# The loop over units of a cross attention, written out on four engines

## The diff under test

The hardware loop goes: on TensorE, VectorE, ScalarE and GpSimd all 34 units are emitted one after the other, with the loop's variable put in as 0 and the unit's own number in its place, so that every count and index is a constant. The slots do the same work in the same order. SyncE's loop and the loops of the later stages stay.

```diff
         def over_slots(eng, slot):
 
-            for u0 in range(2):
-                for c in range(NC):
-                    slot(0, u0, c)
-            with eng.Fori(0, NU // 8 - 1) as i:
-                for u0 in range(2, 10):
-                    for c in range(NC):
-                        slot(i * 2, u0, c)
-            for u0 in range(NU - 6, NU + 2):
+            for u0 in range(NU + 2):
                 for c in range(NC):
                     slot(0, u0, c)
```

## What the kernel has to compute

```python
def _L0_xattn_ref(x, context, Wq, Wk, Wv, Wo):
    DIM = 256
    H = 16
    DH = 64
    INNER = H * DH
    SCALE = DH ** (-0.5)
    B, L, _ = x.shape
    R = context.shape[1]
    q = (x @ Wq).reshape(B, L, H, DH).transpose(0, 2, 1, 3)
    k = (context @ Wk).reshape(B, R, H, DH).transpose(0, 2, 1, 3)
    v = (context @ Wv).reshape(B, R, H, DH).transpose(0, 2, 1, 3)
    scores = jnp.einsum('bhld,bhrd->bhlr', q, k) * SCALE
    attn = jax.nn.softmax(scores, axis=-1)
    out = jnp.einsum('bhlr,bhrd->bhld', attn, v)
    out = out.transpose(0, 2, 1, 3).reshape(B, L, INNER)
    return out @ Wo

x = x + _L0_xattn_ref(_layernorm(x, axis=-1), ctx_1024, ...)
x = x + _L0_attn_ref(_layernorm(x, axis=-1), ...)
x = x + _L0_ffn_ref(_layernorm(x, axis=-1), ...)
```

## The kernel as it stood

| | before |
|---|---|
| median of 3 runs (lowest to highest) | 1642.75 us (1641.76 to 1647.71) |
| profiled execution: its time, its span | 1644.49 us, 1642.7 us |
| instructions | 27388 |
| TensorE busy | 1601.4 us, 97% |
| VectorE busy | 1191.7 us, 73% |
| ScalarE busy | 990.7 us, 60% |
| GpSimd busy | 946.7 us, 58% |
| instruction queues q8 and q14 | 1.18 MB and 0.53 MB |
| mean granted TensorE clock | 0.993 of full speed |

### One profiled run, no edit

The page is one execution under the profiler, slowest core; times in us unless marked ns, Lnnn a source line. Parts: engine busy times, 40 slices in busy tenths (PEclk is TensorE's granted clock), DMA queues, the critical chain, the costliest instruction groups (busy, mean ns, idle before and its releaser), DMA issues. The chain is left out here.

```text
span 1642.7 us, 27388 instructions
## 1 busy us (share of the span) xinstructions
PE 1601.4 (97%) x8976; PEld 1266.1 (77%) x8976; DVE 1191.7 (73%) x1734; ACT 990.7 (60%) x1675; POOL 946.7 (58%) x606
## 2 busy tenths in 40 slices
PE   7999999999999999999999999999999998879999
PEld 6787778777777787777877787778777775568888
DVE  4877777777677767777777777777787886675555
ACT  4666665666566666665667566656666663553332
POOL 3666575756575667575656666665666655451120
PEclk9999999999999999999999999999999998899999
DMA  6111110101020201011111111111111002001110
GB/s 225 47 40 42 40 43 22 60 21 61 12 71 11 70 12 41 31 49 35 49 33 41 42 39 43 39 43 39 43 40 42 20 1 74 29 1 58 39 38 26
DMA packets 59609, 70.13 MB, mean 43 GB/s; under 512 B 3776, under 2 KB 58320, under 8 KB 59472
## 3 DMA queue, kind: packets, MB, share of 16 engines
q1 hardware_dynamic: 59472, 68.42, 13.4%
HBM read 67.36 MB, written 1.05 MB: 42 GB/s over the span
## 5 line engine op out<-in xcount | busy, mean ns | idle before, releaser
L281 POOL TENSOR_TENSOR pT_lo<-pex,pT_hi 128x512 fp32r<-128x512 f32 (+1 forms) x416 | 598.2, 1449 | 247.8 <-ACT pT_hi L350 245.3
L344 ACT ACTIVATE sT<-ps_s 128x512 f32<-128x512 f32 (+1 forms) x416 | 247.5, 595 | 454.1 <-DVE smax L485 350.7
L448 DVE TENSOR_TENSOR acc<-acc,pex 128x512 f32<-128x512 f32 (+1 forms) x352 | 363.4, 1032 | 0.1
L568 PE MATMUL ps_s<-qk_hi,ctxT_hi 128*128 128x512 f32 (+1 forms) x832 | 339.3, 408 | 4.2 <-issue 3.0
L582 PE MATMUL ps_o<-pT_hi,ctx_hi 128*128 128x512 f32 (+1 forms) x832 | 333.4, 401 | 4.5 <-POOL pT_lo L281 3.3
L485 DVE TENSOR_TENSOR smax<-ps_s,smax 128x512 f32<-128x512 f32 (+1 forms) x352 | 241.0, 685 | 125.6 <-PE ps_s L568 122.8
L582 PE MATMUL ps_o<-pT_lo,ctx_hi 128*128 128x512 f32 (+1 forms) x832 | 329.6, 396 | 0.0
L568 PE MATMUL ps_s<-qk_lo,ctxT_hi 128*128 128x512 f32 (+1 forms) x832 | 329.1, 396 | 0.0
L568 PE MATMUL ps_s<-qk_hi,ctxT_lo 128*128 128x512 f32 (+1 forms) x832 | 328.1, 394 | 0.0
L582 PE MATMUL ps_o<-pT_hi,ctx_lo 128*128 128x512 f32 (+1 forms) x832 | 327.2, 393 | 0.0
L474 DVE TENSOR_TENSOR pex<-sT,ps_m 128x512 f32<-128x512 f32 (+1 forms) x416 | 277.2, 673 | 8.1 <-PE ps_m L607 6.6
(11 more groups left out here) (168 smaller groups left out, 1790.3 us busy)
## 6 DMA issues: line engine op xcount, KB each, us to landing
ctx_raw<-in_ctx_dram SPq DMA_DIRECT2D x64, 384.0 KB, 3.8
ctxT_raw<-in_ctxT_dram SPq DMA_DIRECT2D x48, 384.0 KB, 4.2
w_raw<-in_experts_dram SPq DMA_DIRECT2D x10, 768.0 KB, 4.7
ctxT_raw<-in_ctxT_dram SPq DMA_DIRECT2D x16, 449.0 KB, 3.7
ctx_raw<-in_ctx_dram SPq DMA_DIRECT2D x16, 65.0 KB
wq<-in_Wq_dram SPq DMA_DIRECT2D x2, 512.0 KB, 5.7
wkT<-in_WkT_dram SPq DMA_DIRECT2D x2, 512.0 KB, 6.6
wv<-in_Wv_dram SPq DMA_DIRECT2D x1, 1024.0 KB, 7.6
```

Of the source, the lines that this page charges most:

```text
L281: pool.tensor_tensor(pT_lo[0:w, m0 % NH_, :], pex[0:w, m0 % NP_, :], pT_hi[0:w, m0 % NH_, :].bitcast(F32), ALU.subtract).then_inc(lo_done, 1)
L344: act.activation(sT[0:w, c, :], ps_s[0:w, BANK[c], :], ACT.Copy).then_inc(s_ready, 1)
L448: dve.tensor_tensor(acc[0:wk, :], q, p, ALU.add).then_inc(acc_done, 1)
L568: last = pe.matmul(ps_s[0:w, BANK[c], :], a[:, t, keys(c)], b[:, u0 % 2, t, u0 // 2 % 2, :], start=t == 0 and k == 0, stop=t == KT - 1 and ...
```

## A guess before measuring

The prediction took TensorE to bound the cross attention: 1642.75 us less 3.0 us for two gaps at its jumps back and 0.5 us of waits for GpSimd gives 1639.2 us, range 1634.5 to 1644.5 us.

## Timing with the edit

About level: a run takes 0.17% less time than it did.

| | before | after |
|---|---|---|
| median of 20 runs (lowest to highest) | 1644.69 us (1641.51 to 1647.71) | 1642.21 us (1638.54 to 1643.79) |
| ratio after to before, 95% interval | | 0.9983 [0.9976, 0.9991] |
| profiled execution: its time, its span | 1644.49 us, 1642.7 us | 1643.59 us, 1641.7 us |

The change saves 2.5 us by the medians, and 1.5 to 3.9 us by the interval (0.0009 and 0.0024 of 1644.69): faster by 0.17%, clear of noise, and inside the half per cent either way to which the forecast gave a chance of 0.86. Of these 3.0 us, 1.9 are the starting point (the kernel before has 1644.69 us over 20 runs and had 1642.75 over the first three), and 1.0 is the saving (3.5 forecast, 2.5 measured).

The account below looks back on a forecast made before the run.

Parts of the forecast that it names:

- these 3.0 us: Whole kernel: the forecast 1639.2 us lies 3.0 us below the measured median.
- TensorE's two gaps at the jumps: Cross attention, end of the loop's first two passes: TensorE's two waits put down to issue go, 3.0 us together.
- The 0.5 us for waits on GpSimd: Cross attention: of TensorE's 3.3 us waiting for pT_lo, 0.5 us counted as possible jumps of the other engines.
- The counts in registers: Cross attention loop: register arithmetic in front of waits seems to cost TensorE nothing; 308 and 309 score matmuls against 309.
- The strongest way to be wrong: 16 newly written-out units: longer code lacks fetched instructions, 1.69 us each, 27 us, giving 1667 us; slower by over 0.5%: 0.08.

## Review

### Why the prediction was right

**The main cause: TensorE's jump back.** The kernel went from 1644.69 to 1642.21 us, 2.5 us less, because TensorE, which bounds the cross attention, no longer jumps back twice: by the traces that gave 3.49 us, and a later start of the program's first units took 1.52 us back. The forecast said that the path loses TensorE's two gaps at the jumps, 3.0 us by the trace's waits, and 0.5 us elsewhere. The first part held. Take the 32 units of the cross attention by the one place in each at which TensorE transposes the maxima: in the kernel before, it went from unit 9 to 10 in 44.57 us and from 17 to 18 in 44.20 us; in the kernel after both take 42.64 us, which is 1.93 + 1.56 = 3.49 us less, while all other steps from unit to unit agree within 0.05 us. With the loop kept on TensorE alone nothing was gained (1644.93 us against 1644.04 us of the kernel before, ratio 1.0002 [0.9992, 1.0012]), and with five jumps in place of two, on all four engines, the kernel took 1650.36 us.

**The gap was sized a little low.** The forecast took the idle time of the trace's rows (1.69 and 1.30 us). What the jump costs is the distance from the start of the last matmul before it to the start of the first behind it, less the 0.23 to 0.24 us that neighbouring matmuls are apart, because the ends of matmuls are modelled and run into the gap: 1.85 us (2.09 less 0.24) at the first jump. The first matmul behind the gap also holds the next one off for 0.33 us in place of 0.23 (416.16 to 416.49 us), which makes it 1.95 us, against the 1.93 us by which the step is longer.

**The 0.5 us for waits on GpSimd was wrong.** The forecast counted 0.5 us of TensorE's 3.3 us of waits for GpSimd's low part of the exponentials (pT_lo) as jumps of the other engines, without a row that showed it. They are 3.5 us after. That the total of 3.5 us forecast met the 3.49 us saved in the loop was luck: this term and the low size of the gaps cancelled.

**What the other engines' jumps cost was not in the sum.** In the kernel before they lie under TensorE's own jump. With TensorE alone written out, VectorE's jump stood for 2.13 us ahead of the reduction of the maxima, and the steps to units 11 and 19 grew by 0.76 and 0.70 us. So by the steps of these traces, of the 3.49 us about 2.0 come from writing out TensorE, and the other 1.5 only when the engines behind it are written out too; those alone bring nothing.

**The counts in registers cost TensorE nothing.** The loop computed its counts and tile indices from its register, and the forecast took this to cost TensorE nothing, from equal numbers of score matmuls in looped and written-out stretches of 168 us. The steps of the units confirm it more sharply: inside the loop, away from the jumps, they were 41.78 to 42.97 us with computed counts and 41.78 to 43.00 us with constants, although the kernel after executes 1766 fewer instructions.

**Straight code didn't hold the engines up.** The strongest way to be wrong, a gap of the jump's size in each newly written-out unit (1667 us), didn't come: no wait of TensorE is put down to issue after the change. The instructions brought in fell from 1.71 to 1.52 MB. Around the first jump there are fetches: from 412 to 418 us six instruction packets before, and none after, as the two views of DMA in that stretch show (before, then after):

```profile
DMA packets 6, 0.07 MB, mean 11 GB/s; under 512 B 0, under 2 KB 0, under 8 KB 0
...
q8 instruction: 2, 0.03, 2.8%
q14 instruction: 4, 0.03, 2.1%
```

```profile
DMA packets 0, 0.00 MB, mean 0 GB/s; under 512 B 0, under 2 KB 0, under 8 KB 0
```

But these packets do not fill the gap. The two on q8, the queue whose packets go with TensorE's loop, run from 413.15 to 414.47 us and from 416.56 to 417.93 us; the gap lies between them, from 414.47 to 416.16 us. At all nine jumps of TensorE in the three kernels that have them, one q8 packet ends within 0.4 us of the gap's start, the next begins 0.3 to 1.0 us after its end, and none moves in between. The Trainium skill's page "Runtime: NRT & Kernel Launch", in the section "Instruction fetch mechanics", says that fetching ahead is purely sequential, and that a taken branch to a place outside what is held forces a fetch before execution goes on. This case's traces agree in part: a jump of TensorE cost 1.56 to 1.93 us and has a fetch ahead of it, and straight code has no gap; but the gap of 1.69 us follows the landing of that packet. What fills the gap itself stays open.

**A missing term: the start, +1.5 us.** The forecast put the time ahead of the loop at no change. In all three traces of the changed kernel unit 1 came at 40.77 to 41.04 us, against 39.25 before, because the first small matmuls ran at half the pace for longer: TensorE's clock records begin, at full speed, at 10.4 us in the kernel before and at 15.2 to 16.5 us in these three. The net change at unit 32 is therefore -1.80 us (3.49 saved, 1.52 given back, and 0.17 lost in small differences over 31 steps), in accord with the 1.5 to 3.9 us of the timed runs. Why the clock rose later stays open.

### What to carry to other kernels

Here a jump back of a hardware loop cost TensorE 1.6 to 1.9 us, with a body of eight units as with one of four, and the body between jumps took the same time looped or written out. So count the jumps on the engine that bounds the stage, multiply, and compare with the run-to-run spread before writing anything out (here two jumps, 0.2%). Where all engines jump at the same place, their gaps lie on top of each other: writing out the engine that bounds the stage brought 2.0 of the 3.5 us, and writing out only those that follow it brought nothing. To compare two traces of a steady pipeline, take the starts of one instruction that comes once per unit: the steps between them agreed within 0.05 us from kernel to kernel and showed 1.93 us at the jump, which counts of matmuls in windows of 168 us did not.

### What the runs showed of the hardware that was not expected

**The pace of the first matmuls.** Sixteen small matmuls took 1.95 us in the three traces of the changed kernel, 1.89 us where TensorE alone was written out, and 1.09 us in the four other kernels, ahead of any unit that the change touches. The granted clock shows it, but not in the views of windows: they have 1.00 from 11 to 15 us in both cases, since they show 1.00 also where a trace has no clock record. The first record, one of full speed, begins at 10.1 to 11.2 us in the four quick kernels and at 15.1 to 16.5 us in the four traces with the slow start. Until then TensorE went at half the pace, the lower of its two levels (1.2 GHz and not 2.4): from 12 to 13 us, pairs of small matmuls start 0.21 us apart after and 0.11 us apart before. In the kernel after the next sixteen matmuls, which start at 15.27 us, take 2.05 us as before; in its second trace, where the record begins at 16.5 us, they take 2.60 us. What TensorE had done up to 11.5 us is the same in both cases: eighteen matmuls, and pauses of 0.63 and 0.87 to 0.88 us. The kernel with one pass over written-out units has the quick start, although TensorE's slots up to unit 1 are the same there. What decides when the clock rises was not found.

**VectorE's sums got slower, at no cost.** The sums over the exponentials (acc<-acc,pex, 128x512) took 1096 ns after and 995 ns before, and VectorE was busy for 1221.2 us in place of 1191.7. They took 1095 and 1094 ns in the two other kernels where VectorE has no jump back, 995 and 986 ns in the two where it has. But in all of these VectorE, ScalarE and GpSimd were looped or written out together, so the runs don't tell whose loop it is. The groups by form, before and after:

```profile
L448 DVE TENSOR_TENSOR acc<-acc,pex 128x512 f32<-128x512 f32 x320 | 318.4, 995 | 0.0
```

```profile
L441 DVE TENSOR_TENSOR acc<-acc,pex 128x512 f32<-128x512 f32 x320 | 350.7, 1096 | 0.0
```

The whole difference lies where GpSimd works at the same time: the sums with no GpSimd instruction beside them take 679 ns before (74 of 320) and 681 ns after (80), the others 1090 and 1234 ns. GpSimd's pT_lo (128x512) went from 1443 to 1485 ns. So the two engines met differently; why a loop changes that was not tried. TensorE's steps didn't move, since both engines have slack.
